# A fused three-phase window-attention kernel on 8 cores: x in pieces of 112 partitions, weights by phase, set-up of later phases between iterations, first bias table spread by DMAs

## What was changed

x is laid out on 112 partitions (the mean row is no longer loaded) and comes in pieces of 1, 1, 2 and 4 blocks for each pair. Weights come in two parts (phase 0; phases 1 and 2), consts in two parts. The first phase's index, its one-hot matrices and its gather are gone: seven DMAs write seven shifted copies of its table, transposed, to DRAM (`bands`), and fourteen more read them into `whole`. The other index is gathered between iterations 2 and 3 of the sweep on PE; the folding of phases 1 and 2 is ahead of PE's iteration 4 and DVE's iteration 5. `V` is initialised from a constant by DVE and ACT, and `Qbd` is no longer cleared. The copies of rows at the phase boundaries are split into 112 partitions and 1. The new `fold_weights(k)`, `fold_scales(k)` and `fold_offsets(k)` hold the same operations as before, for one set of phases (0, or 1 and 2).

```diff
+XR = HI + C
...
-CONSTS = dict(ident=(128,), center=(128,), ones=(128,), headmask=(HP,), imask=(2,), regions=(3, N), spread=(R,), upper=(2,))
+CONSTS = dict(center=(128,), ones=(R,), vpad=(VW,), headmask=(HP,), imask=(2,), upper=(2,),
+              ident=(128,), regions=(3, N), spread=(R,))
+EARLY = 6
...
-        x_in = [[sem(f"x_in{p}{k}") for k in range(2)] for p in range(PAIRS)]
+        weights_in = [sem(f"weights_in{k}") for k in range(2)]
...
-        INDEXES = [("rel_const", [0]), (L1 + "rel_index", [1, 2])]
-        FOLD, GATHER = (7, 0, 1), (2, 3, 4, 5)
+        SETS = ((0,), (1, 2))
+        FOLD, BIASES, GATHER = ((6, 0), (5, 0), (5, 320)), (7, 4, 4), (5, 6, 7)
         PART = [(10 * c, min(10, N - 10 * c)) for c in range(5)]
-
-        LINED = [(strided(S[:, 0, 0, 0, 0, N:N + 1], [[KEYS, 2 * P * HP * 2], [1, KEYS - N]]), 0.0), (V[:], 0.0),
-                 (strided(V[0:N, 0, 0, 0, 0, VS:VS + 1], [[VW, 4 * P * HP * 2], [1, D]]), 1.0),
-                 (strided(V[HI:M2, 0, 0, 0, 0, VS + D:VS + D + 1], [[VW, 4 * P * HP * 2], [1, D]]), 1.0),
-                 (Qbd[:], 0.0), (xn1[:], 0.0), (rsum[:], 0.0)]
+        LOAD = ((0, 1), (1, 2), (2, 4), (4, 8))
+
+        LINED = [(xn1[:], 0.0), (strided(S[:, 0, 0, 0, 0, N:N + 1], [[KEYS, 2 * P * HP * 2], [1, KEYS - N]]), 0.0),
+                 (rsum[:], 0.0)]
...
-            def load_index(k):
-
-                index = A[INDEXES[k][0]]
-                if len(index.shape) == 2:
-                    index = index.rearrange("a b -> (a b)")
-                sp.dma_start(idx[:, :], index.rearrange("(a n) -> a n", a=1).to_broadcast([128, N * N]))\
-                  .then_inc(idx_in[k], 16)
-
             def load_x(pair, part):
 
-                r = slice(0, TOK) if part == 0 else slice(TOK, G * TOK)
-                sp.dma_start(X[:, pair, SHIFT * W + r.start:SHIFT * W + r.stop], A["x"][pair, :, r]).then_inc(x_in[pair][part], 16)
-
-            def store_tables(k):
-
-                sp.wait_ge(gat_done, len(PART) * (k + 1))
-                kept = len(INDEXES[k][1]) * HEADS
-                sp.dma_start(gat[k, 0:kept], gath[32 * k:32 * k + kept]).then_inc(gat_out, 16)
-                sp.wait_ge(gat_out, 16 * (k + 1))
-
-            def load_table(k, t):
-
-                if t:
-                    sp.wait_ge(whole_used, t)
+                a, b = LOAD[part]
+                sp.dma_start(X[0:XR, pair, SHIFT * W + a * TOK:SHIFT * W + b * TOK], A["x"][pair, :, a * TOK:b * TOK])\
+                  .then_inc(x_in[pair][part], 16)
+
+            def load_weights(k):
+
+                a, b = SETS[k][0], SETS[k][-1] + 1
+                sp.dma_start(weights[:, a:b], A["weights"][:, a:b]).then_inc(weights_in[k], 16)
+
+            def shift_table():
+
+                table = A["table0"]
+                for j in range(WIN):
+                    of = bass.AP(table.tensor, table.offset + WIN - 1 - j, [[2 * WIN - 1, HEADS * (2 * WIN - 1)], [1, WIN]])
+                    sp.dma_start(bands[j].rearrange("h a b -> (h a) b"), of).then_inc(bands_out, 16)
+
+            def spread_table():
+
+                sp.wait_ge(bands_out, 16 * WIN)
+                for r in (0, N):
+                    for i in range(WIN):
+                        of = bass.AP(bands.tensor, bands.offset + WIN * (WIN - 1 - i),
+                                     [[BAND, WIN], [WIN * (2 * WIN - 1), HEADS], [1, N]])
+                        sp.dma_start(whole[r + WIN * i:r + WIN * (i + 1), 0].rearrange("p k (h m) -> p (k h) m", m=N), of)\
+                          .then_inc(whole_in, 16)
+
+            def store_tables():
+
+                sp.wait_ge(gat_done, len(PART))
+                sp.dma_start(gat, gath[:, :]).then_inc(gat_out, 16)
+                sp.wait_ge(gat_out, 16)
+
+            def load_table(t):
+
+                sp.wait_ge(whole_used, t)
                 for r in (0, N):
                     for hh in range(2):
-                        h = HEADS * (t - INDEXES[k][1][0]) + HP * hh
+                        h = HEADS * (t - 1) + HP * hh
                         sp.dma_start(whole[r:r + N, 0, hh, :].rearrange("p (h m) -> p h m", m=N),
-                                     gat[k, h:h + HP].rearrange("h (n m) -> n h m", m=N)).then_inc(whole_in, 16)
-
-            load_index(0)
-            sp.dma_start(weights[:], A["weights"]).then_inc(weights_in, 16)
+                                     gat[h:h + HP].rearrange("h (n m) -> n h m", m=N)).then_inc(whole_in, 16)
+
             load_x(0, 0)
-            sp.wait_ge(onehot, len(PART))
-            load_index(1)
+            shift_table()
+            load_weights(0)
             load_x(0, 1)
-            store_tables(0)
-            load_table(0, 0)
-            load_x(1, 0)
-            load_x(1, 1)
-            store_tables(1)
-            load_table(1, 1)
+            spread_table()
+            load_x(0, 2)
+            index = A[L1 + "rel_index"]
+            if len(index.shape) == 2:
+                index = index.rearrange("a b -> (a b)")
+            sp.dma_start(idx[:, :], index.rearrange("(a n) -> a n", a=1).to_broadcast([128, N * N])).then_inc(idx_in, 16)
+            load_weights(1)
+            load_x(0, 3)
+            for part in range(len(LOAD)):
+                load_x(1, part)
+            store_tables()
+            load_table(1)
 
             def wrap_rows(t, pair):
 
                 sp.wait_ge(x2_done, t * STEPS + (pair + 1) * G)
                 low, high = X[:, pair, 0:SHIFT * W], X[:, pair, H * W:HX * W]
                 to, of = (low, high) if PH[t]["shift"] else (high, low)
-                sp.dma_start(to, of).then_inc(wrapped[pair], 16)
+                for a, b in ((0, XR), (XR, R)):
+                    sp.dma_start(to[a:b], of[a:b]).then_inc(wrapped[pair], 16)
 
             def shift_sums(j, wh):
...
-            sweep(iteration, {9: lambda: load_table(1, 2)})
+            sweep(iteration, {9: lambda: load_table(2)})
...
+            act.dma_start(consts[:, 0:width(CONSTS, EARLY)], A["consts"][:, 0:width(CONSTS, EARLY)]).then_inc(const_in[0], 16)
             act.dma_start(tables[:, :], A["tables"]).then_inc(tables_in, 16)
-            act.dma_start(consts[:, :], A["consts"]).then_inc(const_in, 16)
+            act.dma_start(consts[:, width(CONSTS, EARLY):], A["consts"][:, width(CONSTS, EARLY):]).then_inc(const_in[1], 16)
             act.preload_act_table_set("natural_log_exp_and_others")
-
-            def keep_gathered(k):
+            act.wait_ge(const_in[0], 16)
+            for k in range(2, 4):
+                act.activation(V[:, k].rearrange("p w h i v -> p (w h i) v"),
+                               strided(vpad[:, 0:1], [[0, P * HP * 2], [1, VW]]), ACT.Copy).then_inc(v_lined, 1)
+
+            def keep_folded(k):
+
+                act.wait_ge(fold_mm, k + 1)
+                for t in SETS[k]:
+                    at, o = FOLD[t]
+                    m = bank[at]
+                    act.activation(wp[:, t], m[0:OR, o:o + HI], ACT.Copy, scale=1.0 / C).then_inc(folded, 1)
+                    if t < NPH - 1:
+                        act.activation(w2ab[:, t], m[:, o + HI:o + 2 * HI], ACT.Copy, scale=1.0 / C).then_inc(folded, 1)
+                        act.activation(w2c[:, t], m[:, o + 2 * HI:o + 2 * HI + R], ACT.Copy, scale=1.0 / C).then_inc(folded, 1)
...
-            sweep(iteration)
+            sweep(iteration, {5: lambda: keep_folded(0), 7: keep_gathered, 8: lambda: keep_folded(1)})
...
+            dve.wait_ge(const_in[0], 16)
+            for k in range(2):
+                dve.tensor_copy(V[:, k].rearrange("p w h i v -> p (w h i) v"),
+                                strided(vpad[:, 0:1], [[0, P * HP * 2], [1, VW]])).then_inc(v_lined, 1)
+            fold_scales(0)
+            fold_offsets(0)
+            one_hot()
+            dve.wait_ge(const_in[1], 16)
             for t, ph in enumerate(PH):
                 last = dve.tensor_scalar(neg[:, t], regions, ph["neg"], None, ALU.mult)
             chain(last)
-
-            dve.wait_ge(bp_mm, 1)
-            for t in range(NPH):
-                last = dve.tensor_tensor(cols[0:R, t, BP:BP + 1], cols[0:R, t, BP:BP + 1], m[0:R, 32 + t:33 + t], ALU.add)
-            chain(last)
-            dve.sem_inc(bp_added, 1)
-            dve.wait_ge(bp_folded_mm, 1)
-            for t in range(NPH):
-                n = 2 if t < NPH - 1 else 1
-                last = dve.tensor_scalar(cols[0:R, t, BP:BP + n], m[0:R, 40 + 2 * t:40 + 2 * t + n], 1.0 / C, None, ALU.mult)
-            chain(last)
-            dve.sem_inc(bp_folded, 1)
             masked_table(0)
-            for row in range(2):
-                pair_tables(0, row)
+
+            def late_setup():
+                fold_scales(1)
+                fold_offsets(1)
...
+            LATER = {4: first_tables, 5: late_setup, 6: lambda: masked_table(1), 7: lambda: pair_tables(1, 0), 12: lambda: masked_table(2),
                      13: lambda: pair_tables(2, 0), 14: lambda: pair_tables(2, 1)}
```

(220 more changed lines are left out.)

1 line of the change is left out of this document (removed).

## The computation

```python
xn = layernorm(x)                                   # over the 48 channels
qkv = windows(roll(xn)) @ qkv_w + qkv_b             # 6 heads of 8, windows of 49 tokens
attn = softmax(q * scale @ k.T + table[rel_index] + mask)
x = x + roll_back(attn @ v @ proj_w + proj_b)
x = x + gelu(layernorm(x) @ fc1_w + fc1_b) @ fc2_w + fc2_b
```

## Where the time went without the edit

| what | value |
|---|---|
| time, median of 3 runs | 840.69 us (839.55 to 842.8) |
| profiled execution, its own time | 842.53 us |
| its span on the slowest core (core 1); all cores | 840.7 us; 825.1 to 840.7 us |
| busy: PE, DVE, ACT, POOL | 736.5, 572.8, 586.8, 456.6 us |
| the same, first 132 us: PE, DVE, ACT, POOL | 59.0, 40.8, 25.4, 35.5 us |
| issue to landing: weights (1917 KB), consts (325.5 KB), first index (1200.5 KB) | 14.8, 15.0, 8.6 us |
| gather of the second index on PE | 32.60 to 42.78 us |
| mean DMA rate in the first 21 us, and in the next 21 | 210, 49 GB/s |

### Profiler output for the unedited kernel

The page is one execution under the profiler, slowest core; times in us unless marked ns, Lnnn a source line. Parts: engine busy times, 40 slices in busy tenths (PEclk is TensorE's granted clock), DMA queues, the critical chain, the costliest instruction groups (busy, mean ns, idle before and its releaser), DMA issues.

```text
span 840.7 us, 23597 instructions; the slowest of 8 cores (825.1 to 840.7 us)
## 1 busy us (share of the span) xinstructions
PE 736.5 (88%) x8992; PEld 487.5 (58%) x8992; DVE 572.8 (68%) x1024; ACT 586.8 (70%) x898; POOL 456.6 (54%) x460
## 2 busy tenths in 40 slices
PE   3914804899988999999999999999999999999986
PEld 0402603666755766666676666676766666667652
DVE  3403803867887778788878777888787777878731
ACT  1211411787865888888888878888888878888774
POOL 6000710755754575657575756575757566666620
PEclk9865955999998999999999999999999999999998
DMA  7100100000000010000000000000001001010101
GB/s 210 49 27 26 33 27 24 26 19 15 26 14 13 14 30 14 26 14 27 17 26 15 26 14 28 16 25 15 26 14 38 20 28 34 22 41 21 40 28 35
DMA packets 14889, 24.40 MB, mean 29 GB/s; under 512 B 4130, under 2 KB 14024, under 8 KB 14152
## 3 DMA queue, kind: packets, MB, share of 16 engines
q1 hardware_dynamic: 14492, 22.54, 8.8%
q10 hardware_dynamic: 288, 0.35, 0.1%
HBM read 7.96 MB, written 2.58 MB: 13 GB/s over the span
## 4 chain that ended last, share of the span: by engine, by line
PE 78%; DMA 8%; another core or an unknown queue 4%; SPq 4%; issue 3%; DVE 2%; ACT 1%; DVEq 0%; ACTq 0%
PE psum L924 14%; PE psum L911 12%; PE psum L941 9%; PE psum L865 7%; DMA gat<-gath 6%; PE psum L971 5%; PE psum L954 5%; PE psum L988 4%; PE psum L897 4%; PE psum L885 4%; PE psum L1000 4%; PE psum L886 4%; PE psum L979 3%; SPq L283 3%
## 5 line engine op out<-in xcount | busy, mean ns | idle before, releaser
L374 POOL TENSOR_TENSOR S<-S,mx 98x588 f32<-98x588 f32 x192 | 227.6, 1186 | 268.0 <-DVE mx L690 267.8
L924 PEld LDWEIGHTS psum<-consts,S 98*113 98x113 f32 x1152 | 137.3, 179 | 65.1 <-issue 64.7
L676 DVE TENSOR_TENSOR S<-psum,bias 98x588 f32<-98x588 f32 x192 | 143.6, 767 | 45.6 <-PE psum L911 45.3
L924 PE MATMUL psum<-consts,S 98*113 98x98 f32 x1152 | 150.3, 267 | 4.5 <-POOL S L374 3.2
L511 ACT ACTIVATE E<-psum 113x588 f32<-113x588 f32 x192 | 124.8, 652 | 41.4 <-PE psum L924 32.1
L690 DVE TENSOR_REDUCE mx<-S 98x12 f32<-98x588 f32 x192 | 145.9, 760 | 3.3
L911 PE MATMUL psum<-Kbd,Qbd 64*98 64x147 f32 x1536 | 122.3, 296 | 4.1 <-issue 3.7
L911 PEld LDWEIGHTS psum<-Kbd,Qbd 64*98 64x98 f32 x1536 | 105.0, 165 | 25.4 <-issue 16.4
L741 DVE TENSOR_TENSOR oT<-psum,rsum 96x392 f32<-96x392 f32 x96 | 53.5, 560 | 87.0 <-DMA rsum<-inverse 86.5
L357 POOL TENSOR_TENSOR Kbd<-KT,consts 128x588 f32<-128x588 f32 x96 | 111.8, 1185 | 0.0
L386 POOL TENSOR_TENSOR xn<-X,rs 113x343 f32<-113x343 f32 (+3 forms) x112 | 62.5, 584 | 67.2 <-ACT rs L476 33.6
(11 more groups left out here) (80 smaller groups left out, 973.1 us busy)
## 6 DMA issues: line engine op xcount, KB each, us to landing
rsum<-inverse SPq DMA_DIRECT2D x96, 122.5 KB, 2.2
X<-in_x SPq DMA_DIRECT2D x2, 1211.2 KB
out<-X SPq DMA_DIRECT2D x32, 73.5 KB, 1.9
weights<-in_weights SPq DMA_DIRECT2D x1, 1917.0 KB, 14.8
idx<-in_rel_const SPq DMA_DIRECT2D x1, 1200.5 KB, 8.6
idx<-in_L_conv_rel_index SPq DMA_DIRECT2D x1, 1200.5 KB, 9.0
X<-in_x SPq DMA_DIRECT2D x2, 173.0 KB
whole<-gat SPq DMA_DIRECT2D x12, 28.1 KB
```

The source lines that it names most:

```text
L374: pool.tensor_tensor(s, s, m, ALU.subtract).then_inc(sub_done[half][wh], 1)
L676: dve.tensor_tensor(strided(S[:, b, w, 0, 0, 0:1], [[KEYS, 2], [2 * KEYS, 2 * HP], [1, N]]), strided(home(f"scores{half}{wh}")[0:MQ, 0, 0: ...
L924: last = pe.transpose(to[0:M2, n // 4, 128 * (n % 4):128 * (n % 4) + MQ], strided(S[:, j.mod(2), w, h, 0, 0:1], [[1, M2]]), ident[0:MQ, 0:MQ])
```

## Measured

The edit saved 7.9% of the run time.

| | before | after |
|---|---|---|
| time, median of 4 runs | 841.47 us (839.55 to 842.8) | 774.53 us (771.95 to 778.49) |
| ratio, 95% interval | | 0.921 (0.9163 to 0.9258) |
| span of the profiled execution, slowest core | 840.7 us | 776.6 us |
| first shift of the softmax sums issued, median of the 8 cores | 133.5 us | 72.4 us |
| from there to the end of the span, median of the 8 cores | 697.5 us | 697.1 us |

The kernel is 66.9 us faster by the medians. The last two rows come from the first issue of `rsum<-inverse` and the span of each core in the profiled execution: the first shift goes out 61.1 us earlier, and behind it the work takes as long as before. The rest of the 66.9 us is between the cores. The slowest core stands a median 10.4 us behind the median core in the kernel before (4.2 to 14.7 in 13 executions), and 3.1 us in the changed one (1.5 to 7.3 in 4).

What follows compares the result with a forecast made beforehand. Transfers were taken to bound the start. Iteration 5 would begin at 36 + 27 + 8 = 71 us, 66 us earlier, later iterations keeping their work; 840.7 - 66 gives 775 us, range 758 to 796.

Steps and rivals of the forecast that it cites:

- The mechanism: Loads of x: at 113 partitions they move 22 KB/us, like one of sixteen engines; 112 should spread as 128-partition transfers do.
- All loads: Start of the kernel: the 4.9 MB issued from about 16 us, at 210 GB/s, are in by 40 us.
- both stalls: Second centering at 73.12 us and first shift of sums at about 134 us, both put down to slow loads of x.
- The first term: Start of iteration 3 on PE at about 36 us: tables by 18, index at 25, one-hot 5, gather 10.
- The second term: From the first copy out of the values (80.46 us before) to a possible iteration 5 at 107: 27 us.
- the estimated 107: When iteration 5 could have begun in the kernel before, with sums, shift and product added to attention matmuls at 100.67.
- The third term: Late folding of two phases ahead of iteration 5: adds about 8 us, as it took from 26 to 34.
- The copies at the phase boundaries: Copies in the iterations behind iteration 5: they gain a microsecond or two.

## Review

### Why the prediction was right, and where its steps were off

The forecast was 775 us in a range of 758 to 796, and the kernel takes 774.53 us, 0.921 of the time before (0.9163 to 0.9258). The main cause of the 66.9 us is the number of partitions of one DMA. x was loaded with DMAs of 113 partitions; loaded with DMAs of 112, with only its centering matmul cut to match, the old kernel took 783.35 us where it had taken 841.14, so 57.8 us are this alone. The mechanism was forecast; that the sum came out within a microsecond is partly luck, as the parts below show.

**One engine or sixteen.** The prediction read 1211 KB in 55 us, a DMA share of 0.06 and 27 GB/s as one of sixteen engines at work (1/16 is 0.0625), and expected 112 partitions to spread as the 128-partition transfers do. Shown by the runs: in the old kernel a load of 1200.5 KB on 112 partitions lands in a median 10.7 us from its issue, and in the changed kernel the loads run at 272 GB/s with a share of 1.01 from 32 to 41 us. The share is sixteen times as high and the rate ten times; what limits the rate then wasn't looked into. The Trainium skill, DMA: Bandwidth & Descriptors, section "Why a DMA increments its semaphore by 16 and not by 1", has the rule: the number of engines is the largest one up to 16 that divides the slowest dimension of both sides. By it 113 gives 1 and 112 gives 16, and these traces agree (shares of 0.06 and 1.01). With all 113 rows still loaded, but as 112 and 1 in two DMAs, the old kernel took 782.62 us: bytes, layout and the additional row play no part that shows. All loads were expected in by 40 us; DMA was still at a share of 0.99 and 209 GB/s from 41 to 43 us, and fell to 0.25 from 43 to 45. These 3 us did not matter, as the first shift was due only at 74.47.

**Why it stalled twice.** One queue holds the loads of x, the table store and the shift of the softmax sums, in order. The prediction took both stalls, 26 us of PE ahead of the second centering and 31.96 us of waiting ahead of the first shift, as the same slow transfer. With x back on 113 partitions in the changed kernel, iteration 3 began at 59.04 us instead of 83.67 in the old kernel, so small pieces and the new order take away most of the first stall (15.64 us of idle PE were left ahead of the third centering). But PE was idle from 95 to 133 us, and the first shift went out at 135.10. The time was 839.77 us, a ratio of 0.9991 (0.9963 to 1.0019) to the kernel before. The first gain was only moved into the second wait.

**The start of iteration 5.** Its values matmuls are the first on PE that need the shifted sums. The forecast put it at 71 us, as 36 for the start of iteration 3, 27 from there and 8 for the late folding; on the slowest core it was 77.72 (136.96 before), as 41.81, 26.5 and 9.4.

The first term was too small. The index was expected at 25 us and the one-hot began at 31.51. The seven and fourteen small table transfers held the queue until 21.32, not 18, and the index then took 9.55 us from issue to landing, where 7 were left for it:

```profile
1.22 5.70 SPq L287 DMA_DIRECT2D bands<-in_table  x7
...
10.40 10.92 SPq L296 DMA_DIRECT2D whole<-bands  x14
...
21.94 0.42 SPq L323 DMA_DIRECT2D idx<-in_L_conv_rel_index  x1
```

These are the queue's issues in the changed kernel. The gather then ran from 32.89 to 41.10, and iteration 3 began at 41.81, not 36.

The second term hit for a wrong reason. The 27 us were counted from the copy at 80.46 in the trace before, which belongs to iteration 2, and added to the start of iteration 3, which was 3.2 us later there:

```profile
83.67 1.00 PE L897 MATMUL psum<-weights,xn 113*113 113x96 f32 x8 [0.96 <-issue]
```

From there to the estimated 107 are 23.3 us. The changed kernel took 26.5 without the folding, and the old one with x on 112 partitions took 26.5 too (57.80 to 84.29): the 3.2 us of the wrong start stood in for time that was not forecast. A part of it may be the granted clock, 1.00 from 89 to 107 us before, and 0.52 from 51.0 to 54.9 and from 64.4 to 68.4 us in the changed kernel; no run shows that it is.

The third term, the late folding, was put at 8 us "as it took from 26 to 34". In the trace before, the folding of all three phases ran from 24.64 to 32.60, so 8 us is the price of three and not of two; two thirds of it would be 5.3 us (an estimate from this row). It took 9.4 (54.96 to 64.36), at a granted clock of 0.50. Left out, the kernel took 765.52 us, 9.0 less, so it is on the path as forecast.

**The copies at the phase boundaries.** The forecast of one or two microseconds isn't borne out: from the first shift to the end the median core took 697.5 us before and 697.1 after.

**Why 775 was hit all the same.** The first shift goes out 61.1 us earlier by the medians of the cores, and over all executions the median core's span goes from 830.2 to 769.1 us, again 61.1 less, where 66 were forecast. The time counts the slowest core. It stood a median 10.4 us behind the median core before and stands 3.1 us behind it after, and the forecast had nothing on that. This makes up for the late iteration 5; it is luck. Why the cores lie closer together was not tried.

**What the new order is worth.** The first centering runs at 5.12 instead of 43.96 us, yet over the old kernel with x on 112 partitions the changed one gains only 8.8 us (783.35 - 774.53). By the trace the lead is given back to the wait for the index, the gather on PE and the late folding; how much each of the first two costs by itself wasn't tried. On the median core the gain is only 3.0 us (772.1 to 769.1), and the rest is again the slowest core, 8.8 us behind the median one with x on 112 partitions in the old order and 3.1 in the new. With 113 partitions the new order shows the same sign, 5.6 where it was 10.4.

### What to carry to other kernels

Look at the partition count of every large DMA, and read the DMA share. Here a load that held it near 1/16 for tens of microseconds was on one engine, and one row less, or the odd row in a DMA of its own, was worth 57.8 us where all the rest of the change added 8.8. A wait booked to a small store or a small shift in a queue that works in order can be the load ahead of it, as it was here. Pieces only move such a wait, as long as the queue as a whole is not done when the next small transfer is due. Work moved from a set-up into the first iterations of a pipeline isn't hidden there by itself: 9.4 us of folding cost 9.0. And a forecast that is added up for one core says nothing of how far the slowest core stands from the others; read all cores before and after.

### What was not expected of the hardware

In the changed kernel the granted clock was 1.00 (2.4 GHz) from 41 to 51 us, where PE was busy 5.90 of 10 us, and then fell. The late folding behind it, mostly weight loads and matmuls of one column, kept PE busy 8.71 of 9.50 us and ran at 0.50 (1.2 GHz) throughout: this work did not bring the clock back. Behind it came the usual matmuls of an iteration, with PE busy all of the time from 64.4 to 68.4 us at 0.52, and then the clock was at 1.00 from 68.4 to 77. A pair of the folding's matmuls took 0.52 us, where the same pair in the old set-up, behind the gather and with the clock at 1.00, took 0.34. After, then before:

```profile
51.00:54.90 3.90, 3.45 (x13) 2.79 (x14) 1.93 (x3) 0.00 (x0) 3.69 (x4) 0.52 0.00 0
55.88 0.52 PE L859 MATMUL psum<-weights 113*113 113x1 f32 x2
...
24.60:28.50 3.90, 3.90 (x31) 3.77 (x30) 2.15 (x6) 0.53 (x1) 0.00 (x0) 1.00 0.06 27
25.11 0.34 PE L814 MATMUL psum<-weights 113*113 113x1 f32 x2
```

In the old set-up, too, the clock fell while the folding ran: it was 1.00 up to 29.6 us and 0.51 from 29.6 to 36, with PE busy all the time, and 0.96 from 36 to 43, in the gather. So the folding became dearer by its new place, and that is why two phases took 9.4 us where three had taken 8.
